# Perceiver block with a mixture of experts: each token's two experts through slots in DRAM, in one pass at the end

## The edit

The eight experts are no longer computed for every token. In the tail the four `down` steps and their eight additions are gone. `hidden` now has the tokens on partitions (two matmuls of 512 columns in place of eight of 128). DVE works out for each token and each of its two experts a slot, expert x 320 + place (or a spare row where the expert was full), and the weight (`wk`). POOL multiplies out the silu into `row`, writes behind the 512 features the number of the row where the result is to go (`iota`), and scatters the 128 rows of 2064 bytes to `rows_at` in DRAM by an indirect DMA, twice per pair (`scat0`, `scat1`); the second waits until the first has landed. ACT puts `x2` by in DRAM (`keep_x2`) in place of the store.

Behind the last pair comes one pass over the 2560 slots, in 20 chunks of 128. SP loads a chunk from `rows_at` into one of four buffers, PE turns it (four transposes), ACT copies it, PE multiplies it by its one expert, 256 columns (a chunk in five lies over the edge of two experts and is done in two halves of 64 slots), DVE copies the result out and POOL scatters it to `results` by indirect DMA. Then SP reads `results` back, DVE adds both results of each token with their weights to `x2`, and ACT stores.

So that unused slots hold nothing harmful, SP writes a row of zeros over `rows_at` and `results` in the first batch (`clear`, 22 DMAs of 258 KB and 16 of 256 KB). Apart from that `SLOTS`, `CUTS`, `RSTD_SLOT` and `PUT_OFF` are written anew, and the normalisation of the queries (`NA`, DVE) is now an instruction of POOL. The diff, cut:

```diff
+TOKENS, SLOTS_IN_ALL = B * TQ, E * CAPACITY
+CHUNKS = SLOTS_IN_ALL // P
+ROW = 4 * (HID // 4 + 1)
+QUADS = BP // 4
...
-    [D0, v_(5), k_(3, 0), S0, a_(2, 5), S1, NA, a_(2, 6), pv_(2), D1, a_(2, 7), D2, T],
-    [D0, a_(3, 0), k_(3, 1), v_(6), a_(3, 1), S0, D1, a_(3, 2), D2, T, S1, a_(3, 3)],
+    [D0, S0, k_(3, 0), S1, a_(2, 5), a_(2, 6), D1, pv_(2), a_(2, 7), D2, T],
+    [D0, a_(3, 0), k_(3, 1), v_(6), a_(3, 1), D1, S0, D2, a_(3, 2), S1, a_(3, 3), T],
...
-        "p_turned1", "pv", "at_turned", "self_out", "ln3_turned", "router", "cumsum", "hidden",
-        "down0", "down1", "down2", "down3"]
+        "p_turned1", "pv", "at_turned", "self_out", "ln3_turned", "router", "cumsum", "hidden"]
...
+            def clear(part):
+                if part == 0:
+                    sp.wait_ge(row_ready, 2)
+                for n in range(part, CHUNKS + TOPK, 4):
+                    sp.dma_start(rows_at[n * P:(n + 1) * P, :], row).then_inc(rows_cleared, 16)
+                for n in range(part, TOPK * TOKENS // (2 * P), 4):
+                    sp.dma_start(results[n * 2 * P:(n + 1) * 2 * P, :].rearrange("(p r) c -> p (r c)", r=2),
+                                 row[:, 0:2 * C]).then_inc(rows_cleared, 16)
...
             def tail_only(p):
-                sp.wait_ge(out_done, 16 * BP + 16)
+                sp.wait_ge(rows_out, 16 * TOPK * BP)
+                for n in range(CHUNKS):
+                    if n >= 4:
+                        sp.wait_ge(rows_turned, n - 3)
+                        sp.wait_ge(result_made, n - 3)
+                    sp.dma_start(in_rows[n % 4], rows_at[n * P:(n + 1) * P, :]).then_inc(rows_in[n % 4], 16)
...
+                        pool.wait_ge(q_rstd, b + 3)
+                        g.tensor_scalar(xq[:], xq[:], xq_mv[:, 0:1], xq_mv[:, 3:4], ALU.subtract,
+                                        ALU.mult).then_inc(q_norm_step, 1)
...
+                elif n in ("scat0", "scat1"):
+                    k = int(n[4])
+                    if k == 1:
+                        pool.wait_ge(rows_out, (p * TOPK + 1) * 16)
+                    g.iota(row_to, pattern=[[0, 1]], base=k * TOKENS + p * P, channel_multiplier=1).then_inc(t_pool, 1)
+                    tail_wait(pool, "pool", f"to{k}", p)
+                    tail_wait(pool, "dve", "slot", p)
+                    g.indirect_dma_start(rows_at, bass.IndirectOffsetOnAxis(ap=slot_of[:, k:k + 1], axis=0), row,
+                                         None).then_inc(rows_out, 16)
...
+                for n in range(CHUNKS):
+                    pool.wait_ge(result_made, n + 1)
+                    g.indirect_dma_start(results, bass.IndirectOffsetOnAxis(ap=goes_to[:, n:n + 1], axis=0),
+                                         made_rows(n), None).then_inc(result_out[n % 4], 16)
...
-                    for m in range(KH):
-                        ins = full(x_ps[:, m * P:(m + 1) * P], lambda k: w_gate[:, k, m * P:(m + 1) * P],
-                                   lambda k: xnT[:, k, :], KC)
-                elif n.startswith("down"):
-                    need("pool", "hid")
-                    j = int(n[4])
-                    ins = full(x_ps[:], lambda k: hidden[:, k, :],
-                               lambda k: w_down[:, k, j * 512:(j + 1) * 512], KH)
+                    ins = full(x_ps[:], lambda k: xnT[:, k, :], lambda k: w_gate[:, k, :], KC)
...
+                def expert(n):
+                    pe.wait_ge(turned_copied, n + 1)
+                    if n >= 2:
+                        pe.wait_ge(result_made, n - 1)
+                    first, last = n * P // CAPACITY, (n * P + P - 1) // CAPACITY
+                    edge = P if first == last else last * CAPACITY - n * P
+                    for lo, hi, e in ((0, edge, first), (edge, P, last)):
+                        if lo < hi:
+                            ins = full(expert_ps[n % 2][lo:hi, 0:C], lambda k: turned[n % 2][:, k * P + lo:k * P + hi],
+                                       lambda k: w_down[:, k, e * C:(e + 1) * C], KH)
+                    ins.then_inc(expert_done, 1)
```

202 lines of the change are left out of this document (146 added, 56 removed).

## The program it belongs to

```python
x = x + xattn(layernorm(x), ctx, ...)   # 16 heads of 16, q from x, k and v from the 1601 rows of context
x = x + attn(layernorm(x), ...)         # causal self-attention over the 64 tokens of a batch
x = x + moe(layernorm(x), ...)          # below, with N = 2048 tokens, 8 experts, top 2

gates = softmax(xf @ w_router.T)                          # (N, 8)
topk_gates, topk_idx = top_k(gates, 2)
expert_mask = one_hot(topk_idx, 8).sum(axis=1)
capacity = ceil(N / 8 * 1.25)                             # 320
keep = take_along_axis(expert_mask * (cumsum(expert_mask, 0) - 1 < capacity), topk_idx, 1) > 0
topk_gates = topk_gates * keep
topk_gates = topk_gates / (topk_gates.sum(-1) + 1e-06)
hidden = silu(xf @ w_gate.T)                              # (N, 512), one for all experts
combine = (topk_gates[:, :, None] * one_hot(topk_idx, 8)).sum(axis=1)
for e in range(8):
    y = y + combine[:, e:e+1] * (hidden @ w_down[e].T)    # 512 -> 256
```

## Baseline

| | us |
|---|---|
| median of 3 runs | 2053.3 (2051.39 to 2055.23) |
| the profiled execution | 2051.78 |
| its span in the profile | 2050.0 |
| PE busy | 1944.6 |
| DVE busy | 1154.8 |
| ACT busy | 850.0 |
| POOL busy | 599.5 |
| `down` matmuls, PE busy | 234.0 |

### One profiled run, no edit

The page is one execution under the profiler, slowest core; times in us unless marked ns, Lnnn a source line. Parts: engine busy times, 40 slices in busy tenths (PEclk is TensorE's granted clock), DMA queues, the critical chain, the costliest instruction groups (busy, mean ns, idle before and its releaser), DMA issues.

```text
span 2050.0 us, 57808 instructions
## 1 busy us (share of the span) xinstructions
PE 1944.6 (95%) x24672; PEld 1680.0 (82%) x24672; DVE 1154.8 (56%) x2420; ACT 850.0 (41%) x1595; POOL 599.5 (29%) x563
## 2 busy tenths in 40 slices
PE   5999999999999999999999999999999999999965
PEld 4898888888898878888888897878888788897843
DVE  4555646556565565646556565556646556564522
ACT  3454444344443434444344443434434343453510
POOL 4233322232332323333232322323233232332100
PEclk9999999999999999999999999999999999999987
DMA  5886545455465535645455564535645554554300
GB/s 143 209 212 149 133 110 141 106 120 136 121 143 125 123 95 144 146 110 128 118 120 124 123 145 121 131 93 138 147 114 125 124 122 113 134 135 118 76 6 3
DMA packets 184862, 252.16 MB, mean 123 GB/s; under 512 B 19616, under 2 KB 183840, under 8 KB 184096
## 3 DMA queue, kind: packets, MB, share of 16 engines
q1 hardware_dynamic: 180000, 244.27, 49.8%
q10 hardware_dynamic: 4608, 4.20, 0.6%
HBM read 63.61 MB, written 2.10 MB: 32 GB/s over the span
## 4 chain that ended last, share of the span: by engine, by line
PE 79%; DVE 7%; DMA 5%; SPq 3%; POOL 2%; issue 2%; ACT 1%; POOLq 0%; DVEq 0%; ACTq 0%
PE yz_ps L939 23%; PE x_ps L945 17%; PE s_ps L988 8%; PE s_ps L989 8%; PE yz_ps L971 8%; PE o_ps L1004 7%; DMA ctx_raw<-in_ctx_t 4%; SPq L379 3%; PE x_ps L1068 2%; PE x_ps L1086 1%; DVE xq L741 1%; PE yz_ps L945 1%; DVE maxima L721 1%; PE x_ps L1043 1%; DVE k_lo L714 1%
## 5 line engine op out<-in xcount | busy, mean ns | idle before, releaser
L721 DVE TENSOR_REDUCE maxima<-yz_ps 128x1 f32<-128x384 f32 (+1 forms) x1024 | 556.6, 569 | 249.5 <-PE yz_ps L971 234.0
L580 ACT ACTIVATE probs<-s_ps 128x512 f32<-128x512 f32 (+1 forms) x832 | 481.3, 596 | 352.8 <-PE s_ps L989 343.9
L988 PE MATMUL s_ps<-q_pair,k_pair 128*128 128x256 f32 (+1 forms) x1664 | 465.2, 303 | 0.0
L989 PE MATMUL s_ps<-q_max,k_one 65*128 65x256 f32 (+1 forms) x1664 | 432.1, 283 | 0.0
L498 POOL CAST ctx_hi<-ctx_raw 128x768 fp32r<-128x768 f32 (+1 forms) x128 | 109.2, 853 | 934.7 <-PE yz_ps L939 667.9
L971 PE MATMUL yz_ps<-k_hi,q_hi 128*128 128x384 f32 (+1 forms) x1024 | 343.0, 370 | 18.3 <-DVE k_lo L714 14.9
L989 PEld LDWEIGHTS s_ps<-q_max,k_one 65*128 65x128 f32 (+1 forms) x1664 | 310.0, 186 | 14.5 <-issue 12.1
L988 PEld LDWEIGHTS s_ps<-q_pair,k_pair 128*128 128x128 f32 (+1 forms) x1664 | 309.9, 186 | 13.7 <-issue 11.0
L592 ACT ACTIVATE k_hi<-yz_ps,bk 128x384 fp32r<-128x384 f32 (+1 forms) x256 | 152.2, 595 | 315.5 <-PE yz_ps L939 305.5
L714 DVE SCALAR_TENSOR_TENSOR k_lo<-yz_ps,bk,k_hi 128x384 fp32r<-128x384 f32 (+1 forms) x256 | 162.3, 634 | 200.7 <-ACT k_hi L592 196.6
L616 ACT ACTIVATE v_sb<-yz_ps 128x256 f32<-128x256 f32 (+2 forms) x296 | 134.8, 470 | 297.5 <-PE yz_ps L939 290.8
(11 more groups left out here) (135 smaller groups left out, 2353.5 us busy)
## 6 DMA issues: line engine op xcount, KB each, us to landing
ctx_raw<-in_ctx_t SPq DMA_DIRECT2D x96, 384.0 KB, 4.5
k_pair<-k_hi SPq DMA_DIRECT2D x192, 192.0 KB, 3.9
k_pair<-k_lo SPq DMA_DIRECT2D x192, 192.0 KB, 4.0
k_one<-k_hi SPq DMA_DIRECT2D x192, 192.0 KB, 4.1
q_pair<-q_hi SPq DMA_DIRECT2D x128, 128.0 KB, 3.0
ctx_raw<-in_ctx_t SPq DMA_DIRECT2D x32, 449.0 KB, 4.9
k_pair<-k_hi SPq DMA_DIRECT2D x64, 224.5 KB, 4.2
k_pair<-k_lo SPq DMA_DIRECT2D x64, 224.5 KB, 4.7
```

What stands on the lines that cost most here:

```text
L580: s.activation(probs[n % PROBS][0:r, m * 512:(m + 1) * 512], s_ps[(2 * n + m) % 3][0:r, :], ACT.Exp).then_inc(probs_ready, 1)
L721: v.tensor_reduce(maxima[:, gr, j:j + 1], yz(b - 1, a_(gr, j))[:, 0:real_cols(gr)], AX.X, ALU.max).then_inc(a_reduced, 1)
L988: mm(o, k_pair[:, m, hf, cols], q_pair[c][:, m, hf], start=True, stop=False)
L989: ins = mm(o, k_one[:, m, hf, cols], q_max[c][:, m, hf], start=False, stop=True)
```

## On the chip

The edit saved 5.8% of the run time.

The changed kernel takes **1934.0 us** (median of four runs, 1928.05 to 1934.78) against 2052.35 (median of the four runs of the kernel before beside it): a ratio of 0.9416, 95% interval 0.9394 to 0.9439. The forecast was 1946 in a range of 1905 to 2000. The profiled execution is the fastest of the four, 1928.05 us with a span of 1926.3, so its readings stand some 6 us under the median.

A forecast was written before the change was run, and what follows sets the result against it. PE, busy 1944.6 of 2050.0 us, was taken to bound the steady part. The span was 2050.0 - 218 (steady part) + 28 (start) + 83 (end) = 1943.0, giving a median of 1946 us, range 1905 to 2000.

The forecast's parts named there:

- PE's work out of the steady part, 13.9 us a pair and most of the waits: Steady part, 15 pairs: removing `down` steps gives 208.5 us, waits 8.2, `hidden` 1.5; together 218 us.
- What else moves in a pair is hidden as long as PE stays the limit: Steady part: work added on DVE, POOL and ACT, including two scatters per pair, costs no time.
- the new order at 0: Steady part: new slot order taken as 0; PE's idle time bounds its gain at 3.0 us per pair, 45 in all.
- The 9.3 us of slack before `qT_hi`: End of a batch on POOL: `qT_hi` waits 9.3 us, room for the two scatters ahead of it.
- The start, 28 us: Batches 0 and 1: clears of 10.0 MB in 38 DMAs where transfers are the limit add 28 us, between 10 and 45.
- It can take up 9 us: Batch 1: its 7.8 MB need 31 of 40.5 us, so it can absorb 9 us of the clears.
- The end, 106.3 us from the end of the silu: After the last silu: scatters 11.6, first load and turn 5.6, chunks 56, last result 5.9, read-back 27.2; 83 more than before.
- POOL's hold of an indirect DMA, taken as 1.5 us: Scatters and pass: each indirect DMA occupies POOL for 1.5 us, bounded by 0.34 and 4.8.
- The clock in the pass: Pass at the end: priced at full clock; 5.0 us a chunk if every chunk ran at the lower level.
- B: Pass paced by a cold clock, 5.0 us a chunk, or POOL holding each indirect DMA until landing, 4.8: 1990 us; chance 0.17.
- C: Steady part: `down` steps were cover for DVE's maxima; DVE late by 5 us per pair, 75 in all: 2021 us; chance 0.08.
- D: Indirect DMAs hold POOL ahead of `qT_hi`; gain gone from 4.7 us each, 2098 at 5.5, 1970 at 3.1; chance 0.04.

The follow-up runs named there:

- no_down2: The kernel before, its order kept, without the experts' part (`down` steps and eight additions), the result stored as soon as `x2` is made: 1817.9 us.
- no_scatter: The changed kernel with its new order, without the blocks' two scatters per pair and every wait for them: 1911.7 us.
- old_moved: The changed kernel with the order of before, VectorE's slot-number operations and GpSimd's first indirect DMA of a block put elsewhere: 1938.7 us.
- clear_later: The changed kernel with one block of zeros written in batch 0, other slots copied from it in batches 2 and 3, `results` filled in batches 4 to 19: 1900.7 us.
- both: The changed kernel with the clears moved out of batch 0 and 512 instead of 256 bytes per partition for GpSimd's descriptors: 1882.3 us, ratio 0.9162.
- clear_small: The changed kernel with 38 more DMAs of 8 KB at the same places of SP's queue as the clears: 1938.1 us.

## Looking back

### Why the prediction came out as it did

**The total** was 12 us high against the median, inside the range. The sign and the mechanism of the gain were those of the forecast; two of its three parts were off by 6 and 11 us in the same direction, and the third came out right by luck. By its own steps:

- *PE's work out of the steady part, 13.9 us a pair and most of the waits* (-218 with `hidden`): right. no_down2 isolates it, with the order held: 1596.7 against 1811.35 us, -214.7 (without the 1.5 us of `hidden`).
- *"What else moves in a pair is hidden as long as PE stays the limit"*, and *the new order at 0*: these are the steps that were wrong, and they were wrong together. The added steps are nearly hidden at the places that the new order gives them, where the scatters still cost 16.4 us (no_scatter). At places taken from the old one they cost 63.5 us, and the new order is worth 77.6 in the changed kernel. Between the two, the steady part came out 14 us better than with the work just taken out; the forecast missed it by 10.7. Not all of the 14 are the new order's: old_moved, in the old order, already lies 7.7 us under no_down2 (1588.9 against 1596.7), little more than what two traces can differ by. What fits is that the normalisation of the queries has gone to GpSimd, since no_down2's wait of 13.6 us for the maxima is gone from old_moved; no run moves it alone. I bounded the order by PE's idle time in the kernel before, 3.0 us a pair. That bound holds for what an order can give to the old work; it says nothing of what an order saves the new steps from. The 9.3 us of slack before `qT_hi`, too, were those of the kernel before: in no_scatter, at the place where the scatters stand, 1.3 us are left.
- *The start, 28 us*: measured 21.6. The clears themselves cost about what was priced: without them in batch 0 the second copy comes 26.1 us sooner (clear_later; 22.5 in both). What the forecast lacked is that batch 0 begins 5.9 us sooner in the changed kernel. The price was right by a reason that was half right: it was made of bytes, and the issue of 38 DMAs only named as the upper bound. When the clears are doubled, the DMAs as such bring 10.9 us and the bytes 14.7. "It can take up 9 us", of batch 1, was wrong: half of the clears are issued beside batch 1, which grew by 17.0 us, and batch 0 by 10.5. The 40.5 us that stood for batch 1 came from a window cut 6.7 us too late.
- *The end, 106.3 us from the end of the silu*: measured 107.1, by errors that cancel. Two scatters with their landing took 8.1 us, not 11.6 (second issue at 1823.90, landed by 1827.3); the first load 2.8, not 4.5; PE's chunk 2.17 us and 3.3 over an edge, not a mean of 2.7; the read-back 22.7, not 27.2. Against these, the stretch from the first turn to the read-back took 73.5 us, not 63, for the one step that was missed: **POOL's hold of an indirect DMA, taken as 1.5 us, was 2.9 or more**. The instruction shows 0.96, and the rest is the wait until the one before has landed. I took the figure from the work of writing 128 addresses and did not ask where they are written and when that room comes free. The bounds, 0.34 to 4.8, held it. That the end comes within 1 us of the forecast is luck.
- *The clock in the pass*: 0.89 and 0.86, near but under the full clock I priced; the first turns stand behind 10.9 us without work, at 0.50. A pass cold in every chunk, beside which the prediction named the Trainium skill (TensorE: Matmul & The Clock Gate, section "HAM oscillation — how this bites in real kernels"), would have shown 0.50; the trace does not agree with it here.

**The rivals.** B named two mechanisms. The cold clock did not come. The other did: GpSimd held each indirect DMA until the one before had landed, with the room of 256. It cost 20 us and not 44, since a landing took 2.8 us where B had 4.8 for issue and landing, and since PE ran ahead into free buffers in the first half of the pass. C gave 2021 us, and the changed kernel with the old order takes 2010, but not for C's reason: without `down` steps and without additions the old order has no loss. D's mechanism, GpSimd held ahead of `qT_hi`, is real in both orders. In the old one PE waits 25.5 us for it; in the new one 9.1, all in the batches that begin behind the scatters, where `qT_hi` is cut 3.3 us after the copy (1042.00) and in no_scatter 1.8 us before it (1028.68). D's price was too high because an indirect DMA held GpSimd for 0.95 to 1.22 us, not for 4.7; none was held near the 3.1 us that D also names.

### What to carry to other kernels

- A step that is added beside a busy engine is not hidden by that engine's share; it is hidden by its place. Ask of each what stands behind it on its own queue, and what the engine next to it is doing at that moment. Here the places of two steps were worth 71 us.
- The duration shown for an indirect DMA is not its pace. Look at the distance from one to the next and at idle time put down to "issue"; if it stays when the data are ready, a run with more room for the descriptors tells whether that is the cause. Here it gave 20 us.
- Set-up writes that only a later stage needs should not be issued where transfers are already the limit: spread over later batches, the same 10 MB cost nothing that could be seen here.

### What the runs showed of the hardware that was not expected

- An indirect DMA of 128 rows of 1 KB (the results) shows 0.96 us of GpSimd with either room, but one followed another at 2.9 us at best with 256 bytes per partition for descriptors, when the one before had landed, and at 1.73 at best with 512.
- A VectorE operation on 128x2 elements took 1.98 us beside GpSimd's subtraction of 900 columns, 161 ns elsewhere, and 468 on average beside pieces of a quarter.
- In the start of clear_small 38 DMAs of 8 KB held SP's queue for 26.1 us, 0.69 each, and 22 of 258 KB for 14.9, 0.68 each: the issue of a DMA was no cheaper for being small.
